# Attention and a top-2 mixture of experts on one core: the experts are moved three steps forward, and one combine moves from GpSimd to VectorE

**Trace summary.** One profiled execution on the slowest core, in us unless ns is written; L12 is line 12 of the kernel. 1 busy time (PEld: TensorE's weight loads), 2 busy tenths in 40 slices (PEclk: granted clock), 3 DMA queues, 4 the chain that ended last, 5 costly groups with the idle time before them and its releaser, 6 DMA issues.

```text
span 656.8 us, 14012 instructions
## 1 busy us (share of the span) xinstructions
PE 580.0 (88%) x4604; PEld 282.0 (43%) x4605; DVE 491.1 (75%) x870; ACT 393.3 (60%) x844; POOL 255.4 (39%) x403
## 2 busy tenths in 40 slices
PE   4437999999999998799999998998999999999782
PEld 2213232332333332233233232335888888888421
DVE  6978798798898889999979888984444444444285
ACT  1101777786786884677678687884444444444680
POOL 4251106206204211514666767641444444444350
PEclk9755899999999999999999999998999999999996
DMA  6576060770671572352173075111221221221382
GB/s 182 137 153 128 1 110 21 150 129 6 147 122 34 130 125 49 96 103 61 35 177 97 17 177 126 40 31 42 61 59 58 56 56 56 60 58 48 97 228 81
DMA packets 63947, 58.20 MB, mean 89 GB/s; under 512 B 7196, under 2 KB 59932, under 8 KB 62348
## 3 DMA queue, kind: packets, MB, share of 16 engines
q1 hardware_dynamic: 59576, 48.63, 34.2%
q0 software_dynamic: 4320, 8.89, 4.4%
HBM read 28.78 MB, written 28.32 MB: 87 GB/s over the span
## 4 chain that ended last, share of the span: by engine, by line
PE 62%; DVE 15%; ACT 11%; DMA 5%; issue 5%; SPq 2%; POOL 0%; ACTq 0%; DVEq 0%; POOLq 0%
PE ps L630 13%; PE ps L544 12%; PE ps L579 12%; ACT probs L723 9%; PE ps L651 7%; DVE negm L918 6%; PE ps L640 3%; PE ps L495 3%; DVE x_sb L1071 3%; PE ps L467 2%; PE ps L557 2%; DMA k_st<-terms 2%; PE ps L474 1%; PE ps L626 1%; PE ps L491 1%
## 5 line engine op out<-in xcount | busy, mean ns | idle before, releaser
L918 DVE TENSOR_REDUCE negm<-ps 128x2 f32<-128x1024 f32 x256 | 309.1, 1221 | 41.9 <-PE ps L557 34.7
L723 ACT ACTIVATE probs<-ps 128x512 f32<-128x512 f32 x512 | 279.9, 598 | 98.3 <-PE ps L544 93.8
L557 PE MATMUL ps<-k_st,q_st 48*128 48x512 bf16 x512 | 170.4, 402 | 10.3 <-DVE negm L918 10.3
L544 PE MATMUL ps<-q_st,k_st 51*128 51x512 bf16 x512 | 171.0, 388 | 8.1 <-ACT probs L723 1.9
L579 PE MATMUL ps<-probs,v_st 128*32 128x256 f32 x2048 | 164.1, 392 | 9.7 <-ACT ctx_sb L763 4.4
L1261 POOL DMA_INDIRECT results<-v_stage,y_to x71 | 68.1, 958 | 110.9 <-DVE v_stage L1091 108.3
L630 PE MATMUL ps<-w_sb,xn 128*128 x284 | 97.5, 466 | 0.0
L1098 DVE TENSOR_TENSOR parts<-rest,ps 128x352 f32<-128x352 f32 x71 | 37.0, 521 | 80.7 <-PE ps L630 79.8
L544 PEld LDWEIGHTS ps<-q_st,k_st 51*128 51x128 bf16 x512 | 39.6, 93 | 130.1 <-ACT probs L723 95.5
L1181 POOL CAST msplit<-negm 128x16 bf16<-128x16 f32 x32 | 6.8, 214 | 203.4 <-DVE negm L918 203.4
L579 PEld LDWEIGHTS ps<-probs,v_st 128*32 128x32 f32 x2048 | 41.2, 108 | 90.2 <-issue 83.1
(11 more groups left out here) (152 smaller groups left out, 536.6 us busy)
## 6 DMA issues: line engine op xcount, KB each, us to landing
terms<-parts SPq DMA_DIRECT2D x32, 192.0 KB
q_st<-terms SPq DMA_DIRECT2D x16, 384.0 KB
k_st<-terms SPq DMA_DIRECT2D x16, 384.0 KB
slots<-blank SPq DMA_DIRECT2D x12, 387.0 KB, 7.5
xt<-slots SPq DMA_DIRECT2D x71, 64.5 KB, 1.8
terms<-parts SPq DMA_DIRECT2D x32, 128.0 KB
w_sb<-in_w SPq DMA_DIRECT2D x16, 176.0 KB
x_sb<-in_x SPq DMA_DIRECT2D x8, 256.0 KB, 5.1
```

Source lines behind the costliest of these rows:

```text
L544: nc.tensor.matmul(score_bank(b, s, j), k_st[par][own, h // 2, kb * P:(kb + 1) * P], q_st[par][own, h // 2, :], start=True, stop=True).the ...
L557: last = nc.tensor.matmul(ps_m[:, 2 * half + hh, :], q_st[mb][own, 2 * mg + pr, qb * P:(qb + 1) * P], k_st[mb][own, 2 * mg + pr, :], start ...
L723: nc.scalar.activation(probs[:, n % 8, :], score_bank(b, s, j), ACT.Exp, scale=float(HD) ** -0.5).then_inc(probs_made, 1)
L918: nc.vector.tensor_reduce(negm[:, g % 2, qb, 2 * pr:2 * pr + 2], ps_m[:, 2 * half:2 * half + 2, :], axis=AX.X, op=ALU.max, negate=True).th ...
```

**Starting point.**

- median of three runs: 657.22 us
- profiled execution, its own time / span: 658.67 us / 656.8 us
- mean granted TensorE clock: 0.954
- busy: TensorE, VectorE, ScalarE, GpSimd: 580.0, 491.1, 393.3, 255.4 us
- chain that ended last, by engine: PE 62%, DVE 15%, ACT 11%, DMA 5%, issue 5%
- chain, line 1071 (VectorE's combines): 3%
- loads of an expert tile's rows, issue to landing: 1.8 us
- granted clock in 640 to 644, 644 to 648, 648 to 656 us: 1.00, 0.53, 0.50

**Task.**

```python
xn = _layernorm(x, axis=-1)
x = x + _L0_attn_ref(xn, W_Q, W_K, W_V, W_O) + _L0_ffn_ref(xn, Wg, W1, W2, W3)

# attention: 16 heads of 8, rotary positions
scores = jnp.einsum('bhqd,bhkd->bhqk', q, k) / math.sqrt(HEAD_DIM)
ctx = jnp.einsum('bhqk,bhkd->bhqd', jax.nn.softmax(scores, axis=-1), v)
return jnp.einsum('bld,ed->ble', ctx, W_O)

# experts: 8 of width 352, the best two of each row
w, idx = jax.lax.top_k(jax.nn.softmax(xt @ Wg.T), 2)
w = w / (w.sum(axis=-1, keepdims=True) + 1e-20)
h = jax.nn.silu(jnp.einsum('td,ehd->teh', xt, W1)) * jnp.einsum('td,ehd->teh', xt, W3)
y = jnp.einsum('te,ted->td', cw, jnp.einsum('teh,edh->ted', h, W2))
```

**Patch.** The expert stage is placed behind step 3 of the last batch in place of step 6. The first two pairs of results are loaded at step 4, the other two at step 6, and the stores begin at step 10, on SyncE's queue. GpSimd combines batch 0 alone, in step 5; VectorE combines the seven others, one a step from step 8 (as before, when there were six). Two waits for the addition of an attention output go or become an earlier one.

```diff
-POOL_COMBINES = (2, 5)
+POOL_COMBINES = (0,)
 DVE_COMBINES = [c for c in range(B) if c not in POOL_COMBINES]
...
-EXPERTS_AT = 6
+EXPERTS_AT = 3
...
                 if (b, s) == (B - 1, EXPERTS_AT + 1):
                     load_results(range(0, B // 4))
-                if (b, s) == (B - 1, max(EXPERTS_AT + 1, 10)):
-
+                if (b, s) == (B - 1, EXPERTS_AT + 3):
                     load_results(range(B // 4, B // 2))
+                if (b, s) == (B - 1, 10):
                     store_batches()
...
-                i = STEPS * (b - B + 1) + s - EXPERTS_AT - 2
+                i = STEPS * (b - B + 1) + s - 2 * NT
                 if 0 <= i < len(DVE_COMBINES):
                     combine(DVE_COMBINES[i])
...
             def combine(c):
                 dve.wait_ge(y_loaded[c // 2], 32)
 
-                dve.wait_ge(misc_emptied, ORDER[(B - 1, "out", -1)] + 1)
                 for k in (0, 1):
...
-                if (b, s) == (B - 1, max(EXPERTS_AT + 1, 9)):
+                if (b, s) == (B - 1, EXPERTS_AT + 2):
                     combine_some()
...
                     pool.wait_ge(y_loaded[c // 2], 32)
-                    pool.wait_ge(misc_emptied, ORDER[(B - 1, "out", -1)] + 1)
+                    pool.wait_ge(misc_emptied, ORDER[(c + 1, "out", -1)] + 1)
```

**Forecast.** The prediction took VectorE to set the end before the change and ScalarE's chain after it. From 657.2 us it took 5.8 for the earlier last transpose and 0.6 for the clock: 650.8 us, range 648.0 to 655.5.

**Outcome.** Run time went down by 1.1%.

The changed kernel takes 651.54 us (649.03 to 653.81) against 657.36 us, a ratio of 0.9886 with a 95% interval of 0.9849 to 0.9924: 5.0 to 9.9 us faster. The two medians, of four executions each, are 5.8 us apart; the ratio stands for 7.5 us. The profiled execution has a span of 648.6 us, 8.2 us less than before. The busy times hardly moved (TensorE 581.4, VectorE 486.3, ScalarE 393.3, GpSimd 250.4 us); VectorE's fell by 4.8 us, though it makes one combine more.

A forecast was written before the change was run, and what follows sets the result against it.

The forecast's parts named there:

- VectorE sets the end, 6.5 us late: Behind the expert stage: VectorE's combines cost 6.5 us before; after the change the last transpose starts 5.8 us earlier.
- The experts start 8.4 us earlier: Ahead of the experts: the first transpose starts near 439.3 in place of 447.73, 8.4 us earlier.
- Step 7 and all behind it on ScalarE come 0.7 us later: Behind the moved expert stage: ScalarE's work comes 0.7 us later, and the last context copy ends near 641.9.
- The results land near 617.4, and GpSimd's combine blocks VectorE's first combine until about 622.3: Under the steps with maxima: GpSimd's 4.8 us combine delays VectorE, whose combines and context divisions end near 639.5.
- The clock may hold, worth 0.6 us: Last three products: TensorE's granted clock, 0.5 before, may hold for part, worth 0 to 1.8 us; 0.6 taken.
- Maxima for steps 8 and 12 land just in time: Rows of maxima go out behind 2 MB of result loads each, and are expected to land just in time.
- the feared case: Steps 8 and 12 both wait a full load for maxima: 14 us more, near 664 us; slower had chance 0.06.

**Why the prediction was right, and where its terms were off.**

**Main cause.** In the kernel before, VectorE's combines stood between the last context and the end: it began them at 625.8 us, when the first results landed, and ended at 647.0, while ScalarE had copied the last context by 641.2. Moving the expert stage three steps forward lets the results land under steps in which VectorE has other work, so that its combines begin at step 8, at 619.1 us, and end at 638.3, before the context copy at 640.8. The gain is what VectorE had been late by (6.5 us) and what comes with it; then ScalarE's exponentials set the end. With the move alone (with its loads and waits), and the old split of the combines between GpSimd and VectorE, the kernel took 650.23 us (ratio 0.9893), as much as with the whole change (0.9886). With half of VectorE's combine additions left out and the experts where they were it took 651.53 us (0.9901).

**"VectorE sets the end, 6.5 us late": right.** The last context's transposes start 7.0 us earlier, counted from one event ahead of the change, the turning of the maxima in step 1 of the last batch; the prediction had 5.8.

**"The experts start 8.4 us earlier": 9.3 us.** The term counted the landing of the last scatter, 2.2 us, from the end of its issue; the trace has 2.32 us from its start (434.50), and a row load of 1.78 us behind it.

**"Step 7 and all behind it on ScalarE come 0.7 us later": missed.** The last context copy ends 0.7 us earlier, counted from step 1, so it lies 1.4 us ahead of where the prediction had it. Of this, 0.9 us is the term before this one, 0.3 us a shorter expert stage and 0.2 us shorter steps behind it. The transposes start 0.15 us behind the copy, which the prediction had at nothing, and so 1.2 us lie between 5.8 and 7.0.

**"The results land near 617.4, and GpSimd's combine blocks VectorE's first combine until about 622.3": missed, without effect.** GpSimd started at 614.9: the loads were issued 9.3 us earlier than before, and landed 5.6 us behind the issue of the second one, where it had been 7.2. It was done at 619.6. It ran under VectorE's reductions of scores, which took 1.22 to 1.23 us each, as alone; only one addition of the first combine was held, 0.71 us in place of 0.35. VectorE ended at 638.3, not 639.5, and had 2.5 us to spare.

**"The clock may hold, worth 0.6 us": right in kind, 1.4 us in size.** The stretch from the last transposes to the end fell from 9.1 to 7.7 us. TensorE had idled 7.2 us ahead of them before, and its granted clock was 0.50 for all three products (1.12, 1.12 and 2.07 us); after, it idled 0.8 us, and the first two ran at 1.00 (0.63 and 0.65 us), the third in part (1.68 us). The Trainium skill, TensorE: Matmul & The Clock Gate, What's actually happening, has 1.2 GHz as the default, from which activity releases the engine. The trace before agrees as to the default, with 0.50 behind the 7.2 us of idling; a release does not show in these stretches.

**"Maxima for steps 8 and 12 land just in time": nearly so.** TensorE waited 0.60 us for those of step 8, which went out behind 2 MB of loads, and this wait stands on the chain to the end; for those of step 12 it did not wait. In the feared case both waits together were 14 us (14 and 650.8 are 664.8 us, not the 664 that the prediction named).

**The sum.** The two terms are 7.0 and 1.4, so 8.4 us, in the profiled executions; the prediction had 5.8 and 0.6, so 6.4; between the medians it is 5.8 (657.36 to 651.54), and by the interval 5.0 to 9.9. The profiled execution before lies 1.3 us above its median (658.67), the one after 1.0 us below (650.58), and that makes up most of the difference between 8.4 and 5.8. So the predicted 650.8 us lies 0.7 us from the median, with both terms of the sum too small by about 1 us: close in part by luck.

**What the prediction did not ask: which half of the change does it?** The new split of the combines alone (one on GpSimd, seven on VectorE, the experts behind step 6 as before) gained 2.7 us (654.72 us, ratio 0.9959), the place alone all of it; the two do not add up, as both shorten the same wait. Once the experts stand at step 3, the split only widens VectorE's margin, from nothing to 2.5 us.

**Still open.** With half of VectorE's combines left out of the changed kernel as well, the median was 647.59 us (ratio 0.9862, 0.9821 to 0.9903); its trace agrees with the changed kernel's from step 1 to within 0.3 us, and what differs is the clock of the last product. The stretch ahead of step 1, which no change touches, varied by up to 3 us over eight profiled executions, one for each kernel. Whether the rest of the difference is more than this variation is not settled.

**What to carry to other kernels.**

Where a late stage is bound by an engine that waits for data, look for a place in which the data can land under work of another kind; the gain ends where the next chain (here ScalarE's exponentials) takes over, and the trace before already shows that limit. Check the place by what else stands there in each in-order queue: two steps later, behind step 5, the same kernel took 659.59 us, since four small writes stood ahead of the row loads with no other work for TensorE meanwhile (it waited 5.40 us), and GpSimd's combine stood ahead of the split of the maxima that TensorE was waiting for (4.58 us). Moving work to an idle engine is worth something only if it does not hold the busy one: count what it costs the busy engine, not what it takes off.

**What the runs showed of the hardware.**

A combine on GpSimd (four operations of 128x512, about 4.8 us) holds VectorE's additions of two SBUF operands: four of them took 4.93 us, single ones up to 1.43 us, against 0.35 us alone. That is 3.7 us for VectorE, while making the combine itself takes it 2.2 us; with no combine on GpSimd, and the experts behind step 6, the kernel took 654.19 us against 658.81. Not all of that is the hold: the last context division came 4.4 us earlier, 2.6 us by a shorter row on VectorE and 1.8 us by the order of work. VectorE's reductions from PSUM were not held: 1.22 to 1.23 us beside GpSimd's combine. This is the rule of the Trainium skill, SBUF — State Buffer, Who interferes with whom: a VectorE instruction with two SBUF inputs contends with a GpSimd instruction that reads SBUF, and one with at most one SBUF input, outside the 2-port perf modes, does not. The traces agree with both halves, the second as far as reductions from PSUM go.

TensorE's granted clock also fell to 0.54 and 0.61 for 8 us in the middle of the attention steps in one execution (618 to 626 us, kernel before with half of VectorE's combines), behind a stretch in which the engine was busy for 2.4 of 4 us; value products took 1.08 us there in place of 0.64, and ScalarE's last copy came 2.7 us later than in the kernel before. The kernel before was busy for 2.7 of 4 us at the same place and kept 1.00; what made the two differ is not shown.
